# Selective-scan stage of a graph network: C weighing moved from VectorE to GpSimd, C replicated by DMA, drive in PSUM

## The edit

VectorE keeps the weighing of states 7, 12 and 13; GpSimd does the other 13, each in place in the history buffer. There are four history buffers, and the weighed buffers are gone. C's 16 rows are stored to HBM once for each chunk and read back two at a time, replicated over the partitions, into four slots; these DMAs are issued by ScalarE, which also copies the rows out of PSUM first. TensorE spreads B alone. The two PSUM banks that held C now hold one drive buffer (both halves), in place of two in SBUF, so the drive of state m waits for the scan of m-1. GpSimd's weighing of some states waits for an operation of VectorE's front (`LAST_FRONT`), and its add no longer waits for the next scan. ScalarE keeps the state before it makes the next decay, since weighing in place waits for that.

```diff
--- before.py
+++ after.py
@@ -24,6 +24,9 @@
 FEAT_LOADS = 4
 SPLIT = 4
 STEPS = 16
+CSLOTS = 4
+HISTS = 4
+DVE_WEIGHS = (7, 12, 13)
 NS = 16
 DI = 256
 HALF = DI // P
@@ -34,9 +37,10 @@
 
 
 FRONT_ACT = ["h", "square", "lnvar", "rstd", "norm", "norm_hi", "xc0", "xc1", "tap0", "tap1", "u", "gate0", "gate1",
-             "skip0", "skip1", "dt_signed", "bc_hi", "bc_mid", "raw0", "abs0", "raw1", "abs1", "dexp", "one_e", "dln"]
+             "skip0", "skip1", "dt_signed", "c_rows", "bc_hi", "bc_mid", "raw0", "abs0", "raw1", "abs1", "dexp", "one_e", "dln"]
 FRONT_DVE = ["centre", "scaled", "norm_lo", "conv0", "conv1", "conv2", "conv3", "conv4", "conv5",
              "dt_pair", "bc_rest", "bc_low", "lost", "dt_sum", "dt", "dtu"]
+LAST_FRONT = {2: "centre", 4: "scaled", 5: "norm_lo", 7: "conv5", 10: "bc_rest", 11: "bc_low", 12: "dt_sum", 13: "dtu"}
 FRONT_PE = ["gcn", "mean", "var", "xc0", "xc1", "z0", "z1", "dbc", "dt0", "dt1"]
 
 
@@ -50,6 +54,14 @@
 
 def pe_at(c, name):
     return c * len(FRONT_PE) + FRONT_PE.index(name) + 1
+
+
+def weighed_by_dve(k):
+    return k // NS * len(DVE_WEIGHS) + sum(m <= k % NS for m in DVE_WEIGHS)
+
+
+def weighed_by_pool(k):
+    return k + 1 - weighed_by_dve(k)
 
 
 def row_tiles(w):
@@ -71,6 +83,7 @@
             return ctx.enter_context(nc.semaphore(name))
 
         x1_dram = nc.dram_tensor("x1_dram", (NODES, D), F32, kind="Internal").ap()
+        c_dram = nc.dram_tensor("c_dram", (2, NS, CW), F32, kind="Internal").ap()
 
 
         ctx.enter_context(nc.sbuf_tensor("all_sbuf", [P, (nc.sbuf_usable_end - nc.sbuf_base) // 4 - 32], F32))
@@ -145,7 +158,8 @@
         w_xp_s = place("layer1", "w_xp_s", [P, HALF, P])
         w_dt_pair = place("layer1", "w_dt_pair", [4 * RANK, DI], F32R)
         w_out_s = place("layer1", "w_out_s", [P, HALF, D])
-        pick = place("layer1", "pick", [P, 2 * NS, P], BF16)
+        pick = place("layer1", "pick", [P, NS, P], BF16)
+        c_rep = place("layer1", "c_rep", [P, CSLOTS, 2, CW])
         u = [pair(f"u{k}") for k in range(2)]
         dt = [pair(f"dt{k}") for k in range(2)]
         dtu = [pair(f"dtu{k}") for k in range(2)]
@@ -160,9 +174,7 @@
         x1_in = place("layer1", "x1_in", [P, CW])[:, :].rearrange("p (r d) -> p r d", d=D)
         xc = place("layer1", "xc", [P, HALF, CW + TAPS - 1])
         decay = [pair(f"decay{k}") for k in range(2)]
-        drive = [pair(f"drive{k}") for k in range(2)]
-        weighted = [pair(f"weighted{k}") for k in range(2)]
-        hist = [pair(f"hist{k}") for k in range(2)]
+        hist = [pair(f"hist{k}") for k in range(HISTS)]
         ysum = [pair(f"ysum{k}") for k in range(2)]
 
         w_in_raw = decay[0][:, :, :].rearrange("p h w -> p (h w)")[:, 0:2 * DI]
@@ -175,7 +187,7 @@
         acc = [bank(f"acc{i}") for i in range(2)]
         misc = [bank(f"misc{i}") for i in range(2)]
         b_all = [bank(f"b_all{i}") for i in range(2)]
-        c_all = [bank(f"c_all{i}") for i in range(2)]
+        drive = ctx.enter_context(nc.psum_tensor("drive", [P, HALF, CW], F32))
 
 
         feat_in = [sem(f"feat_in{k}") for k in range(FEAT_LOADS)]
@@ -228,12 +240,14 @@
         front_pe = sem("front_pe")
         conv_tail = sem("conv_tail")
         b_spread = sem("b_spread")
-        c_spread = sem("c_spread")
+        c_stored = sem("c_stored")
+        c_in = [sem(f"c_in{i}") for i in range(CSLOTS)]
         decay_ready = sem("decay_ready")
         drive_ready = sem("drive_ready")
         scanned = sem("scanned")
         state_kept = sem("state_kept")
-        weighed = sem("weighed")
+        dve_weighed = sem("dve_weighed")
+        pool_weighed = sem("pool_weighed")
         summed = sem("summed")
         gated = sem("gated")
         projected = sem("projected")
@@ -265,7 +279,14 @@
             for c in range(NC):
                 one_chunk(c, c % 2)
 
-        item_banks = b_all + c_all
+        def wait_weighed(engine, k):
+
+            if k % NS in DVE_WEIGHS:
+                engine.wait_ge(dve_weighed, weighed_by_dve(k))
+            else:
+                engine.wait_ge(pool_weighed, weighed_by_pool(k))
+
+        item_banks = b_all + [drive[:, 0, :], drive[:, 1, :]]
 
         def items_at(g, all_so_far):
 
@@ -448,22 +469,36 @@
                     pool.dma_start(w_xp_s[:, :, 32 * k:32 * k + 2 * NS], xp[:, :, RANK:RANK + 2 * NS]
                                    ).then_inc(late_weights_in, 16)
 
-            def add_up(c, m, nxt, par):
+            def weigh(c, m, f, t):
+
+                if c is None or m in DVE_WEIGHS:
+                    return
+                k = c * NS + m
+                pool.wait_ge(scanned, k + 1)
+                pool.wait_ge(state_kept, k + 1)
+                pool.wait_ge(c_in[k // 2 % CSLOTS], (k // 2 // CSLOTS + 1) * 16)
+                if t is not None and m == 2:
+                    pool.wait_ge(gated, t + 1)
+                if f is not None and m in LAST_FRONT:
+                    pool.wait_ge(front_dve, dve_at(f, LAST_FRONT[m]))
+                w = width(c)
+                h_ = hist[k % HISTS][:, :, 0:w]
+                nc.gpsimd.tensor_tensor(h_, h_, c_rep[:, k // 2 % CSLOTS, m % 2:m % 2 + 1, 0:w].broadcast_to([P, HALF, w]),
+                                        ALU.mult).then_inc(pool_weighed, 1)
+
+            def add_up(c, m, par):
 
                 if c is None:
                     return
-                pool.wait_ge(weighed, c * NS + (m + 1))
-                if m + 1 < NS:
-                    pool.wait_ge(scanned, c * NS + (m + 2))
-                elif nxt is not None:
-                    pool.wait_ge(scanned, nxt * NS + 1)
+                k = c * NS + m
+                wait_weighed(pool, k)
                 if m == 0:
                     pool.wait_ge(front_act, act_at(c, "skip1"))
                 else:
-                    pool.wait_ge(summed, c * NS + m)
+                    pool.wait_ge(summed, k)
                 w = width(c)
                 y = ysum[par][:, :, 0:w]
-                nc.gpsimd.tensor_tensor(y, y, weighted[m % 2][:, :, 0:w], ALU.add).then_inc(summed, 1)
+                nc.gpsimd.tensor_tensor(y, y, hist[k % HISTS][:, :, 0:w], ALU.add).then_inc(summed, 1)
 
             def one_round(a, f, s, t, par):
                 if f is None and s is None and t is None:
@@ -475,13 +510,14 @@
 
                         pool.wait_ge(pick_cleared, k + 1)
                         nc.gpsimd.affine_select(out=pick[:, :, :], in_=pick[:, :, :], compare_op=ALU.not_equal,
-                                                fill=1.0, base=-32 * (k + 1), pattern=[[-1, 2 * NS], [0, P]],
+                                                fill=1.0, base=-32 * (k + 1), pattern=[[-1, NS], [0, P]],
                                                 channel_multiplier=1).then_inc(pick_cleared if k < 2 else pick_ready, 1)
                 for n in range(STEPS):
+                    weigh(s, n, f, t)
                     if n == 0:
-                        add_up(t, NS - 1, s, par)
+                        add_up(t, NS - 1, par)
                     else:
-                        add_up(s, n - 1, None, 1 - par)
+                        add_up(s, n - 1, 1 - par)
 
             rounds(one_round)
 
@@ -603,12 +639,35 @@
                                                scale=Aneg_c[:, h, m:m + 1])
                 ins.then_inc(decay_ready, 1)
 
+            def store_c(c):
+
+                act.wait_ge(front_act, act_at(c, "c_rows"))
+                if c >= 2:
+                    act.wait_ge(summed, (c - 1) * NS)
+                w = width(c)
+                nc.scalar.dma_start(c_dram[c % 2, :, 0:w], rest_s[48:48 + NS, 0:w]).then_inc(c_stored, 16)
+
+            def load_c(c, m):
+
+                if c is None:
+                    return
+                k = (c * NS + m) // 2
+                act.wait_ge(c_stored, (c + 1) * 16)
+                if k >= CSLOTS:
+                    for j in range(2):
+                        wait_weighed(act, 2 * (k - CSLOTS) + j)
+                w = width(c)
+                nc.scalar.dma_start(c_rep[:, k % CSLOTS, :, 0:w],
+                                    c_dram[c % 2, None, m:m + 2, 0:w].broadcast_to([P, 2, w])
+                                    ).then_inc(c_in[k % CSLOTS], 16)
+
             def keep_state(c, m):
                 if c is None:
                     return
-                act.wait_ge(scanned, c * NS + (m + 1))
-                w = width(c)
-                nc.scalar.activation(state[:, m, :], hist[m % 2][:, :, w - 1], ACT.Copy).then_inc(state_kept, 1)
+                k = c * NS + m
+                act.wait_ge(scanned, k + 1)
+                w = width(c)
+                nc.scalar.activation(state[:, m, :], hist[k % HISTS][:, :, w - 1], ACT.Copy).then_inc(state_kept, 1)
 
             def one_round(a, f, s, t, par):
                 if f is None and s is None and t is None:
@@ -625,9 +684,11 @@
                     return
                 for n in range(STEPS):
```

(70 more changed lines are left out.)

## What the kernel has to compute

```python
def _mamba(h, w_in, conv_w, conv_b, w_xp, w_dt, b_dt, A_log, D_skip, w_out):
    xz = h @ w_in
    xc, z = (xz[:, :D_INNER], xz[:, D_INNER:])            # D_INNER = 256
    xpad = jnp.pad(xc, ((D_CONV - 1, 0), (0, 0)))
    xconv = sum((xpad[k:k + L] * conv_w[:, k] for k in range(D_CONV))) + conv_b
    u = jax.nn.silu(xconv)
    dbc = u @ w_xp
    dt = jax.nn.softplus(dbc[:, :DT_RANK] @ w_dt + b_dt)
    B = dbc[:, DT_RANK:DT_RANK + D_STATE]                 # D_STATE = 16
    C = dbc[:, DT_RANK + D_STATE:]
    dA = jnp.exp(dt[:, :, None] * A[None])
    dBu = dt[:, :, None] * B[:, None, :] * u[:, :, None]
    def step(hst, inp):
        dAt, dBut, Ct = inp
        hst = dAt * hst + dBut
        return (hst, hst @ Ct)
    _, ys = lax.scan(step, zeros, (dA, dBu, C))
    y = ys + u * D_skip
    y = y * jax.nn.silu(z)
    return y @ w_out

h = relu(layernorm(x));  x = x + relu(adj @ (item_feat @ W_item.T + b_item) + (h @ W_user.T + b_user))
h = relu(layernorm(x));  h = relu(adj @ h @ gcn_w + gcn_b);  x = x + mamba(layernorm(h), ...)
```

## Where the time went without the edit

| what | value |
| --- | --- |
| time, median of 3 | 3067.49 us (3067.2 to 3068.01) |
| profiled execution, its own time | 3067.31 us |
| its span in the trace | 3065.2 us |
| PE busy | 2849.3 us (93%) |
| DVE busy | 2747.1 us (90%) |
| ACT busy | 1789.9 us (58%) |
| POOL busy | 812.3 us (27%) |
| HBM read / written | 816.14 / 10.24 MB |

### Its profile

One profiled execution on the slowest core, in us unless ns is written; L12 is line 12 of the kernel. 1 busy time (PEld: TensorE's weight loads), 2 busy tenths in 40 slices (PEclk: granted clock), 3 DMA queues, 4 the chain that ended last, 5 costly groups with the idle time before them and its releaser, 6 DMA issues. The chain is left out here.

```text
span 3065.2 us, 29041 instructions
## 1 busy us (share of the span) xinstructions
PE 2849.3 (93%) x9873; PEld 1727.6 (56%) x9873; DVE 2747.1 (90%) x2605; ACT 1789.9 (58%) x2427; POOL 812.3 (27%) x374
## 2 busy tenths in 40 slices
PE   8999999999999999999999999999999999999742
PEld 7888888888888884444444444444444444444421
DVE  7888888888888871399999999999999999999998
ACT  6888888888888870355444444444444544445542
POOL 5100000000000002044444444444444444444444
PEclk9999999999999999999999999999999999999855
DMA  9999999999999999776666667666666766675400
GB/s 340 360 365 377 373 365 378 371 368 378 372 367 378 365 327 325 264 243 235 223 232 231 226 233 243 227 231 225 234 231 236 234 229 223 234 240 195 117 7 7
DMA packets 207432, 828.31 MB, mean 270 GB/s; under 512 B 19186, under 2 KB 79524, under 8 KB 206772
## 3 DMA queue, kind: packets, MB, share of 16 engines
q1 hardware_dynamic: 206612, 825.81, 75.3%
q0 software_dynamic: 672, 0.65, 0.1%
HBM read 816.14 MB, written 10.24 MB: 270 GB/s over the span
## 5 line engine op out<-in xcount | busy, mean ns | idle before, releaser
L1048 PE MATMUL acc<-adjb,node_h 128*128 128x512 f32 (+1 forms) x3120 | 1378.5, 590 | 0.0
L466 POOL TENSOR_TENSOR ysum<-ysum,weighted 128x1024 f32<-128x1024 f32 (+1 forms) x320 | 741.8, 2318 | 1148.7 <-DVE hist L869 1104.1
L804 DVE TENSOR_TENSOR adj_lo<-adjb,adj_hi 128x1536 fp32r<-128x1536 f32 (+1 forms) x520 | 888.5, 1728 | 165.8 <-ACT adj_hi L544 161.3
L1048 PEld LDWEIGHTS acc<-adjb,node_h 128*128 128x128 f32 x3120 | 599.9, 193 | 649.7 <-issue 624.4
L544 ACT ACTIVATE adj_hi<-adjb 128x1536 fp32r<-128x1536 f32 (+1 forms) x520 | 745.6, 1452 | 167.5 <-DMA adjb<-in_adj_main 82.3
L869 DVE TENSOR_TENSOR_SCAN hist<-decay,state,drive 128x512 f32<-128x512 f32 (+1 forms) x640 | 793.2, 1278 | 1.8 <-issue 0.4
L602 ACT ACTIVATE decay<-dt,Aneg_c 128x512 f32<-128x512 f32 (+1 forms) x640 | 419.5, 703 | 331.4 <-DVE hist L869 328.0
L1039 PE MATMUL acc<-adj_hi,item_lo 128*128 128x512 f32 (+1 forms) x1560 | 607.8, 390 | 4.7 <-DVE adj_lo L804 4.2
L1040 PE MATMUL acc<-adj_lo,item_hi 128*128 128x512 f32 (+1 forms) x1560 | 599.9, 385 | 0.0
L1041 PE MATMUL acc<-adj_hi,item_hi 128*128 128x512 f32 (+1 forms) x1560 | 599.9, 385 | 0.0
L884 DVE TENSOR_TENSOR weighted<-hist,c_all 128x1024 f32<-128x1024 f32 (+1 forms) x320 | 378.7, 1183 | 5.7 <-PE c_all L1103 5.6
(11 more groups left out here) (128 smaller groups left out, 1703.9 us busy)
## 6 DMA issues: line engine op xcount, KB each, us to landing
adjb<-in_adj_main SPq DMA_DIRECT2D x988, 768.0 KB, 5.8
adjb<-in_adj_last SPq DMA_DIRECT2D x52, 408.0 KB, 4.2
x_in<-in_x SPq DMA_DIRECT2D x19, 256.0 KB, 6.7
x_dram<-x_s SPq DMA_DIRECT2D x19, 256.0 KB, 6.7
x_in<-x_dram SPq DMA_DIRECT2D x19, 256.0 KB, 4.8
out_rows<-x_in SPq DMA_DIRECT2D x19, 256.0 KB, 5.2
node_h<-in_featT SPq DMA_DIRECT2D x3, 1280.0 KB, 9.2
adjr<-in_adj_rest SPq DMA_DIRECT2D x38, 32.0 KB, 5.4
```

Source lines behind the costliest of these rows:

```text
L466: nc.gpsimd.tensor_tensor(y, y, weighted[m % 2][:, :, 0:w], ALU.add).then_inc(summed, 1)
L804: nc.vector.tensor_tensor(adj_lo[:, slot, :, 0:w], adjb[:, slot, :, 0:w], adj_hi[:, k % SPLIT, :, 0:w].bitcast(F32), ALU.subtract).then_in ...
L1048: ins = nc.tensor.matmul(acc[par][:, 0:w], node_h[:, cols], adjb[:, slot, j, 0:w], start=(t == 0), stop=False)
```

## Expected

VectorE was taken to set the pace, TensorE close behind. A chunk falls from 90.9 to 85 us: 106 us over eighteen chunks, plus 15 in the last two; 3067 - 121 = 2946, predicted as 2945 us, between 2880 and 3025.

## Measured

The kernel now needs 3.6% more time.

The changed kernel took 3179.64 us (median, 3178.45 to 3181.28), the kernel before beside it 3067.69 us: a ratio of 1.0365, 95% interval 1.0347 to 1.0383, so 112 us slower. The profiled execution has a span of 3178.3 us.

What follows compares the result with a forecast made beforehand.

Steps and rivals of the forecast that it cites:

- the contention term: VectorE's front in the scan stage: GpSimd overlapping most two-operand work was put at 3 us a chunk.
- The bytes of C's replication: C's DMA in the scan stage: 4 MB written a chunk beside a DMA share of 0.69, given nothing on the path.
- The latency of the single drive buffer: Drive and scan wait for each other, about 0.1 us twice per state, 3 us a chunk.
- The lock step with TensorE: VectorE (81 us) and TensorE (83) step together through B's two banks and the front's chain: 85 us a chunk.
- The gain of 15 us expected in the last two chunks: Last two chunks, little TensorE work: pace turns from VectorE's to nearly GpSimd's 69 us, some 15 us gained.
- The rival named in the prediction: GpSimd's operations stretch from 2.37 to 3.3 us, 29 take 96 us a chunk: about 3165 us; slower given 0.08.

## Afterwards

### Why the prediction was wrong

**The main cause.** A GpSimd elementwise operation and a VectorE operation whose two tensor operands are both in SBUF exclude each other for whole instructions here, and the change keeps GpSimd busy for 75% of the stage. With GpSimd's operations cut to 16 of 512 columns and nothing else changed, the kernel took 2947.17 us against 3179.64. A chunk (512 nodes, 16 states) took 97.0 us with the change and 85.6 with GpSimd cut short. The lengthening per chunk, each operation's mean in the changed kernel less that with GpSimd cut short, is: convolution 6 x (1.469 - 0.746) = 4.3 us, two steps of the softplus (ta and dt) 2.1 each, gate 2.0, splitting the rows of B (parts) 1.7, VectorE's own three weighings 1.1, two norm operations 0.5; together 13.9 us, where the kernel before had about 2. Without the gate and the norm operations, which the chain of waits doesn't touch, it is 11.4 us, as much as lies between the two chunks. The 13.9 us alone nearly eat the 15.7 us of weighings that left VectorE. The Trainium skill, "SBUF — State Buffer", sections "SBUF: two separate sides" and "Who interferes with whom", says this: a DVE instruction with two SBUF inputs contends with a GpSimd instruction that reads SBUF, as an exclusive lock for the whole instruction. The traces agree with that rule: with all weighings on VectorE, an add of 2.35 us made a 0.67 us operation 2.46 us long.

**The step that failed** is the contention term. The prediction gave 3 us a chunk to the overlap of GpSimd with the front's operations of two SBUF operands; it measured 13.9. The only lengthening that it had measured was a scan's, by 0.14 us where an add overlapped its first 0.3 us. A size of 3 us takes that as a slight slowing, but the scan had merely met the tail of an add: what an overlap costs is all that is left of the other instruction, up to 2.36 us for each meeting, however short the operation that meets it. The trace of the kernel before had the same sign, since the gate and ta, each meeting 0.3 us of an add, took 1.41 and 1.43 us where they take 1.22 alone.

A second term was put at nothing: VectorE's new waits on ScalarE, 3.0 us a chunk for the copy ahead of `dt_pair` and 1.5 for the kept state. No run takes them away alone, and with GpSimd cut short they didn't keep the chunk from 85.6 us.

**What was right.** VectorE set the pace and 15.7 us of work left it. Scans stayed near 2.45 us and drives at 1.23 beside GpSimd, as the prediction expected of one operand in PSUM. The bytes of C's replication cost nothing: its loads cut to a thirty-second, the kernel took 3179.12 us. The latency of the single drive buffer came out as put, at 3 us a chunk: a plain state takes 3.87 us from drive to drive, where scan and drive alone add up to 3.68, and 16 times 0.19 is 3.0. The lock step with TensorE, expected at 85 us a chunk, is what the kernel with GpSimd cut short shows, 85.6 us with TensorE busy 380.68 of 400, and its 2947 us is nearly the 2945 us forecast. So the forecast is the time of a change whose GpSimd work blocks nobody; that it lies about 2 us from that run is in part luck, since it allowed 3 us of blocking.

**The sum as measured.** A chunk went from 90.9 to 97.0 us, and 18 chunks of 6.1 us are 110 of the 112 us lost. VectorE's busy time in a chunk fell by 0.9 us only and its waits rose by 7.0. Against the 85 us expected, 11 of the missing 12 us are contention beyond the 3 us allowed. Part of it reaches the time through TensorE, which waits for drives while VectorE is blocked (6.55 us behind ta and dt) and then runs at a lower granted clock for a while: 0.67 in the 6 us behind that wait, 0.94 over the stage against 1.00 before. The gain of 15 us expected in the last two chunks did not come either: from the end of the aggregation to the end of the kernel it is 143 us after as before, and 123 with GpSimd cut short, so that blocking took it too.

**The rival named in the prediction** gave 3165 us, near the measured time, for another reason: GpSimd's operations stretched to 3.3 us and set the pace at 96 us a chunk. Single adds do take 3.3 us when they wait for VectorE first, but their mean is 2.65 and the weighings' 2.36, GpSimd is busy 300 of 400 us, and the waits listed for VectorE name none on GpSimd. The time was lost on VectorE.

**How much of it is a matter of order.** With the adds held behind VectorE's front operations, as the changed kernel holds its weighings, the same work took 3082.93 us, 97 us less than the change, at 92.5 us a chunk. It is still not faster than before: an add issued just ahead of the front work still holds up the first operation of it. With all 16 weighings back on VectorE and the adds left free the kernel took 3242.82 us; there 16 adds still block VectorE for about 8 us a chunk. In the changed kernel, too, it is the adds that run beside the front's operations, two beside the convolution and three beside ta and dt in the chunk looked at; the weighings mostly wait for the front, and in that chunk they hold up VectorE's own weighings (by up to 0.9 us) and the two norm operations (by 0.5 together). So the adds that no longer wait for the next scan do nearly all of the blocking, and the moved weighings let more of them fall into the front. In the kernel before that wait was worth much: without it alone, it took 3622.71 us in one run. Whether holding GpSimd back from before the front work on, too, would bring the time under 3067 us wasn't tried.

### What to carry to other kernels

Before giving GpSimd work that VectorE is too busy for, list VectorE's operations by where their operands are: those with two in SBUF took turns with GpSimd here, at up to one whole GpSimd instruction (2.36 us) for each meeting, and those with one in PSUM ran at their own length beside it (a pair of scans 2.45 us, a drive 1.23). Place GpSimd's instructions beside the second kind, and keep long ones away from short two-operand operations on the chain. When a small overlap lengthens an instruction by a little, look at which instruction ended when, before reading the difference as a rate.

### What the runs showed of the hardware

- The exclusion holds for the scan as well: two scans of 1.2 us with decay and drive in SBUF took 4.49 us beside a 2.36 us add, and 2.45 us beside one with the drive in PSUM.
- The blocked time is in the recorded duration of the instruction, not in its idle time. VectorE looked 93% busy in a stage in which 13.9 of every 97 us were spent blocked; only the mean of an operation against its mean elsewhere showed it.
- A GpSimd operation cut to 16 columns of each half (0.25 to 0.31 us in the mean) beside the same VectorE work lengthened its operations by less than 0.1 us in the mean (dt 1.27 us against 1.21 alone): the price went with the length of GpSimd's instruction.
